# Attention output kept by features: row sums inverted compactly, spread by DMA and multiplied in by GpSimd

## The diff under test

The output blocks stay with features on partitions. After ScalarE has copied a block out of PSUM, SyncE gathers its four rows of sums onto 128 partitions of 16 elements, VectorE inverts them, SyncE stores the inverses to DRAM and loads them again, each head's row spread over 32 partitions, GpSimd multiplies the block by them, and SyncE stores it by features. The turn units and the transposes ahead of the output projection go, and with them the opening block's. The last block is divided in the phase by tokens.

```diff
+def gather_sums(m, eng, c):
+    eng.wait_ge(m.o_copied, c + 1)
+    for h in range(HG):
+        eng.dma_start(m.sums[32 * h:32 * h + 32, c % 2], m.o_raw[32 * h + DH:32 * h + DH + 1, c % O_RAWS].rearrange("p (q i) -> p q i", i=DH))\
+           .then_inc(m.sums_in[c % 2], 16)
+def invert_sums(m, dve, c):
+    dve.wait_ge(m.sums_in[c % 2], 16 * HG * (c // 2 + 1))
+    dve.reciprocal(m.sums[:, c % 2], m.sums[:, c % 2]).then_inc(m.inverted, 1)
+def store_inverses(m, eng, c):
+    eng.wait_ge(m.inverted, c + 1)
+    eng.dma_start(m.inverses[c].rearrange("h (q i) -> (h q) i", i=DH), m.sums[:, c % 2]).then_inc(m.inverses_out[c % 2], 16)
+def load_inverses(m, eng, c):
+    eng.wait_ge(m.inverses_out[c % 2], 16 * (c // 2 + 1))
+    for h in range(HG):
+        eng.dma_start(m.spread_inverses[32 * h:32 * h + 32, c % 2], m.inverses[c, h:h + 1].to_broadcast([32, BT]))\
+           .then_inc(m.inverses_in[c % 2], 16)
+def divide_rows(m, pool, c):
+    pool.wait_ge(m.inverses_in[c % 2], 16 * HG * (c // 2 + 1))
+    o = m.o_raw[:, c % O_RAWS]
+    pool.tensor_tensor(o, o, m.spread_inverses[:, c % 2], ALU.mult).then_inc(m.weighed_out, 1)
...
-TURN_LAG = WEIGH_LAG + OPENING + 6
+INVERT_LAG = 9
+DIVIDE_LAG = 24
...
-                last = ends[turned].jobs[-1] if turned < BLOCKS else None
-                if last and (not left or last.unit and at >= last.at + TURN_LAG):
-                    self.units.append(Unit(n, at, "turn", [], turned))
-                    turned += 1
-                elif left:
-                    shared = singles % 2 == 1 and jobs[taken].group.kind == "full"
...
+                shared = singles % 2 == 1 and jobs[taken].group.kind == "full"
...
+    def moves(self):
+        scored_at = [max(job.at for group in self.groups if group.block == block for job in group.jobs) for block in range(BLOCKS)]
+        moves = [(scored_at[b - 1], "queries", b + 1) for b in range(1, BLOCKS - 1)] + [(scored_at[BLOCKS - 2], "opening", 0)]
+        for c in range(BLOCKS - 1):
+            at = self.copied_at[c]
+            moves += [(at + 1, "gather_sums", c), (at + INVERT_LAG + 1, "store_inverses", c),
+                      (at + INVERT_LAG + 6, "load_inverses", c), (at + DIVIDE_LAG + 1, "store_rows", c)]
+        return [(kind, b) for _, kind, b in sorted(moves)]
...
+                def queries(b):
+                    load_next_q(b)
+                    g, j = divmod(b - 1, NB)
...
-                    if b == (NG - 1) * NB - 1:
+                    if b - 1 == (NG - 1) * NB - 1:
                         clear_slots(m, sp)
-                    if b == (NG - 1) * NB + 2:
+                    if b - 1 == (NG - 1) * NB + 2:
                         load_weights(m, sp)
...
-            def normalise(unit):
...
-                dve.reciprocal(recips.rearrange("p t h -> p (t h)"), turned[:, :, DH]).then_inc(recip_done, 1)
...
+                    for b in plan.inverted_after[unit.n]:
+                        invert_sums(m, dve, b)
...
-        def turn_attn(b):
...
         def attend_out(b):
-            pe.wait_ge(turn_taken[1], turns.through("attn", b))
-            rows_out("attend", b, attnT, m.w_o)
+            pe.wait_ge(m.attn_in[b % 2], 16 * (b // 2 + 1))
+            rows_out("attend", b, m.attnT[:, b % 2], m.w_o)
```

More of the change, by code:

```diff
@@ L36 @@
 BIG = 3e38
+PROB_BANKS = 21
+O_RAWS = 3
 Q_PART = [0, 0, 0, 1, 1, 1, 2, 2]
@@ L99, in allocate @@
     m.parts = scratch("parts_dram", [2, 3, D, T], BF16)
-    m.attn = scratch("attn_dram", [T, D])
+    m.attn = scratch("attn_dram", [D, T])
+    m.inverses = scratch("inverses_dram", [NG * NB, HG, BT])
     m.k_stack = m.arena[:, :].bitcast(BF16).rearrange("p (h t) -> p h t", h=NH)
@@ L117, in allocate @@
     m.x_again = [ctx.enter_context(nc.semaphore(f"x_again{i}")) for i in range(NB)]
-    m.attn_rows = Carver(m.arena2).take(2, TT, D)
+    m.attnT = Carver(m.arena2).take(2, KC, BT)
     m.q_in = [ctx.enter_context(nc.semaphore(f"q_in{i}")) for i in range(2)]
@@ L121, in allocate @@
     m.stored = [ctx.enter_context(nc.semaphore(f"stored{w}")) for w in range(4)]
-    m.o_stored = [ctx.enter_context(nc.semaphore(f"o_stored{i}")) for i in range(2)]
+    m.o_stored = [ctx.enter_context(nc.semaphore(f"o_stored{i}")) for i in range(O_RAWS)]
+    m.sums_in, m.inverses_out, m.inverses_in = ([ctx.enter_context(nc.semaphore(f"{name}{i}")) for i in range(2)]
+                                                for name in ("sums_in", "inverses_out", "inverses_in"))
+    m.o_copied, m.inverted, m.weighed_out = (ctx.enter_context(nc.semaphore(name)) for name in ("o_copied", "inverted", "weighed_out"))
+    a = Carver(m.arena, HG * T + BT + PROB_BANKS * BT)
+    m.o_raw = a.take(O_RAWS, BT)
+    m.spread_inverses = a.take(2, BT)
+    m.sums = a.take(2, DH)
     place_opening(m, ctx)
@@ L185, in place_opening @@
     a.take(KC, BT)
-    m.attnT_first = a.take(KC, BT)
+    a.take(KC, BT)
     m.xn_first = a.take(TT, D)
@@ L215, in load_attn @@
 def load_attn(m, eng, b):
-    eng.dma_start(m.attn_rows[:, b % 2], pick(m.attn.rearrange("(b t p) n -> p b t n", p=P, t=TT), b)).then_inc(m.attn_in[b % 2], 16)
+    eng.dma_start(m.attnT[:, b % 2], m.attn[:, b * BT:b * BT + BT].rearrange("(k p) n -> p k n", p=P)).then_inc(m.attn_in[b % 2], 16)
 def load_x_again(m, eng, b):
@@ L262, in widen_gates, with stored_through, wait_stored, store_rows @@
         pool.tensor_tensor(m.gates[:], m.gates[:], sign, ALU.mult).then_inc(widened, 1)
-def open_turn(m, pe, ps):
-    pe.wait_ge(m.attn_in[0], 16)
[L268 to L276, removed]
+def stored_through(c):
+    return 16 * HG * (c // O_RAWS + 1)
+def wait_stored(m, eng, c):
+    eng.wait_ge(m.o_stored[c % O_RAWS], stored_through(c))
+def gather_sums(m, eng, c):
[18 more added lines that the diff above has]
+    pool.tensor_tensor(o, o, m.spread_inverses[:, c % 2], ALU.mult).then_inc(m.weighed_out, 1)
+def store_rows(m, eng, c):
+    g, j = divmod(c, NB)
+    eng.wait_ge(m.weighed_out, c + 1)
+    for h in range(HG):
+        at = (g * HG + h) * DH
+        eng.dma_start(m.attn[at:at + DH, j * BT:j * BT + BT], m.o_raw[32 * h:32 * h + DH, c % O_RAWS]).then_inc(m.o_stored[c % O_RAWS], 16)
+def open_out(m, pe, ps):
+    pe.wait_ge(m.attn_in[0], 16)
     pe.wait_ge(m.w_o_scaled, 1)
@@ L281, in open_out @@
             for k in range(KC):
-                last = pe.matmul(ps[:, c, t * D:t * D + D], m.attnT_first[:, k, at:at + P], m.w_o[:, k], start=k == 0, stop=k == KC - 1)
+                last = pe.matmul(ps[:, c, t * D:t * D + D], m.attnT[:, 0, k, at:at + P], m.w_o[:, k], start=k == 0, stop=k == KC - 1)
         last.then_inc(m.out_made[c], 1)
[L286 to L291, removed]
 def open_norm(m, act):
@@ L779 @@
 SCORE_BANKS = 7
-PROB_BANKS = 21
 WEIGH_LAG = 10
 OPENING = 4
-TURN_LAG = WEIGH_LAG + OPENING + 6
-LEFT_AT = {"open_turn": 24, "open_out": 4}
+INVERT_LAG = 9
+DIVIDE_LAG = 24
+LEFT_AT = 4
+SCALE_AT = 24
 BLOCKS = NG * NB
@@ L840, with __init__ @@
 class Unit:
-    def __init__(self, n, at, kind, jobs, turned=None):
-        self.n, self.at, self.kind, self.jobs, self.turned = n, at, kind, jobs, turned
+    def __init__(self, n, at, kind, jobs):
+        self.n, self.at, self.kind, self.jobs = n, at, kind, jobs
         self.bank, self.slot = at % SCORE_BANKS, at % PROB_BANKS
@@ L863, in __init__ @@
         self.place_weighing()
+        self.place_division()
     def place_jobs(self):
         jobs = [job for group in self.groups for job in group.jobs]
[L869 to L872, removed]
+        n = at = taken = singles = 0
+        opened = False
+        while taken < len(jobs):
             left = len(jobs) - taken
             if n % 4 < 3:
-                if openings and left <= LEFT_AT[openings[0]]:
-                    self.units.append(Unit(n, at, openings.pop(0), []))
-                elif left:
+                if left <= LEFT_AT and not opened:
+                    self.units.append(Unit(n, at, "opening", []))
+                    opened = True
+                else:
                     self.units.append(Unit(n, at, "pair" if left > 1 else "single", jobs[taken:taken + 2]))
@@ L881, in place_jobs @@
             else:
-                last = ends[turned].jobs[-1] if turned < BLOCKS else None
-                if last and (not left or last.unit and at >= last.at + TURN_LAG):
-                    self.units.append(Unit(n, at, "turn", [], turned))
-                    turned += 1
-                elif left:
-                    shared = singles % 2 == 1 and jobs[taken].group.kind == "full"
-                    singles = 0 if shared else 1
-                    self.units.append(Unit(n, at, "shared" if shared else "single", jobs[taken:taken + 1]))
-                    taken += 1
+                shared = singles % 2 == 1 and jobs[taken].group.kind == "full"
+                singles = 0 if shared else 1
+                self.units.append(Unit(n, at, "shared" if shared else "single", jobs[taken:taken + 1]))
+                taken += 1
                 at += 1
```

(180 more changed lines are left out.)

## What the kernel has to compute

```python
scores = einsum('bhsd,bhtd->bhst', q, k) / sqrt(16.0)
scores = scores * tril(ones((S, S)))
scores = where(scores == 0.0, -inf, scores)
attn = softmax(scores, axis=-1)
out = einsum('bhst,bhtd->bhsd', attn, v)      # 16 heads x 16 features
x = x + ga * (out @ wo.T)
...                                           # token mixing, delta rule, mixture of experts
```

## The kernel as it stood

| What | Value |
|---|---|
| median of three runs | 2118.44 us (2116.19 to 2118.55) |
| profiled execution | 2118.2 us, span 2116.2 us |
| TensorE busy | 1929.1 us, 91% |
| VectorE busy | 1726.8 us, 82% |
| ScalarE busy | 1436.8 us, 68% |
| GpSimd busy | 942.0 us, 45% |
| from 440 to 640 us (attention) | VectorE 193.54, TensorE 180.73, ScalarE 179.59, GpSimd 72.53 us of 200 |
| from 1490 to 1600 us (by tokens) | TensorE 108.80, VectorE 95.86, ScalarE 54.06 us of 110 |
| clearing the slots | ten transfers of 1040 KB, median 25.4 us from issue to landing |

### Its profile

One profiled execution on the slowest core, in us unless ns is written; L12 is line 12 of the kernel. 1 busy time (PEld: TensorE's weight loads), 2 busy tenths in 40 slices (PEclk: granted clock), 3 DMA queues, 4 the chain that ended last, 5 costly groups with the idle time before them and its releaser, 6 DMA issues. The chain is left out here.

```text
span 2116.2 us, 30354 instructions
## 1 busy us (share of the span) xinstructions
PE 1929.1 (91%) x10299; PEld 824.6 (39%) x10427; DVE 1726.8 (82%) x2529; ACT 1436.8 (68%) x1953; POOL 942.0 (45%) x825
## 2 busy tenths in 40 slices
PE   7889999989999989999989999889999978999997
PEld 4442222222221222222222222366666544777775
DVE  6779999999999999999999999757888874443443
ACT  5768999988999988999989999646554521111111
POOL 4764454443334333444433344335665563434434
PEclk9999999999999999999999999999999988999999
DMA  6552120222212021215330010111000104444441
GB/s 211 197 176 46 26 37 17 33 49 46 33 23 33 1 59 35 33 23 153 105 99 14 13 36 23 47 41 39 31 31 11 50 31 135 118 116 101 117 112 25
DMA packets 119040, 133.74 MB, mean 63 GB/s; under 512 B 33498, under 2 KB 109107, under 8 KB 118193
## 3 DMA queue, kind: packets, MB, share of 16 engines
q1 hardware_dynamic: 104304, 117.86, 20.5%
q0 software_dynamic: 14592, 14.08, 3.7%
HBM read 96.85 MB, written 50.63 MB: 70 GB/s over the span
## 5 line engine op out<-in xcount | busy, mean ns | idle before, releaser
L2467 DVE SCALAR_TENSOR_TENSOR arena<-ps,arena 128x1024 f32<-128x1024 f32 (+1 forms) x1071 | 1147.1, 1138 | 42.9 <-ACT arena L2428 34.7
L2428 ACT ACTIVATE arena<-ps 128x1024 f32<-128x1024 f32 (+1 forms) x1194 | 1041.4, 935 | 111.0 <-PE ps L2362 97.7
L2362 PE MATMUL ps<-arena 128*128 128x512 bf16 (+3 forms) x2176 | 581.4, 365 | 104.8 <-DVE arena L2467 78.2
L2378 PE MATMUL ps<-arena,values 128*32 128x512 f32 (+3 forms) x4608 | 565.7, 568 | 7.7 <-ACT arena L2415 4.3
L2484 POOL TENSOR_SCALAR arena<-arena 128x512 f32<-128x512 f32 x123 | 236.1, 1920 | 499.2 <-ACT arena L2433 499.1
L2362 PEld LDWEIGHTS ps<-arena 128*128 128x128 bf16 x2304 | 155.0, 97 | 696.0 <-DVE arena L2467 533.0
L2193 POOL DMA_INDIRECT out<-values,slot_ids x80 | 124.1, 1551 | 213.4 <-DVE values L2063 187.2
L2378 PEld LDWEIGHTS ps<-arena,values 128*32 128x32 f32 x4608 | 94.0, 108 | 231.2 <-issue 185.9
L1763 ACT ACTIVATE arena<-ps 128x320 f32<-128x320 f32 x64 | 28.1, 438 | 227.5 <-PE ps L1573 227.5
L2502 POOL TENSOR_SCALAR_AFFINE_SELECT arena<-arena 128x512 f32<-128x512 f32 (+3 forms) x148 | 81.0, 573 | 211.1 <-DVE arena L2467 211.0
L2487 POOL TENSOR_TENSOR arena<-arena 128x512 f32<-128x512 f32 x123 | 157.1, 1277 | 10.3
(11 more groups left out here) (218 smaller groups left out, 1917.0 us busy)
## 6 DMA issues: line engine op xcount, KB each, us to landing
arena<-parts_dram SPq DMA_DIRECT2D x320, 64.0 KB, 2.3
parts_dram<-arena SPq DMA_DIRECT2D x32, 384.0 KB, 2.9
arena<-parts_dram SPq DMA_DIRECT2D x24, 512.0 KB, 7.2
arena<-in_gate_and_up SPq DMA_DIRECT2D x16, 704.0 KB, 4.2
slots_in_dram<-in_empty_slots SPq DMA_DIRECT2D x10, 1040.0 KB, 25.4
arena<-slots_in_dram SPq DMA_DIRECT2D x16, 650.0 KB, 4.8
arena<-in_L_attn_x SPq DMA_DIRECT2D x8, 512.0 KB, 4.1
arena<-in_rope SPq DMA_DIRECT2D x8, 512.0 KB, 4.5
```

The source lines that it names most:

```text
L2362: last = pe.matmul(ps_s[:, unit.bank + i, p.at:p.at + p.width], m.k_stack[:, group.g % 2 * HG + p.head, p.kt * P:p.kt * P + P], q_stack[:, ...
L2378: last = pe.matmul(ps_o[32 * p.head:32 * p.head + 32, p.w0:p.w0 + p.width], m.values_flat[:, at:at + 32], probs[:, job.at % PROB_BANKS, p. ...
L2428: act.activation(probs[:, unit.slot:unit.slot + n], ps_s[:, unit.bank:unit.bank + n], ACT.Exp, scale=1.0 / DH ** 0.5).then_inc(exped, 1)
L2467: dve.scalar_tensor_tensor(p, ps_s[:, unit.bank:unit.bank + n], 0.0, p, ALU.not_equal, ALU.mult).then_inc(bank, 1)
```

## Measured

Slower: a run takes 1.5% more time than it did.

The changed kernel takes 2148.89 us (median of four runs, 2146.52 to 2152.62) beside 2118.49 us for the kernel before on the same chip: 1.0151 times as long, 95% interval 1.0139 to 1.0163, so 30.4 us slower. The profiled execution has a span of 2145.8 us, 29.6 us more than before.

The account below looks back on a forecast made before the run. VectorE was taken to bound attention, TensorE long stretches of the phase by tokens. A gain of about 28 us against a loss of about 35 us summed to +7 us: 2125 us, range 2088 to 2142.

Parts of the forecast that it names:

- a gain of 28 us: Attention: 15 us from turns replaced by reciprocals, 6 us from masks; 6 us from fewer transposes, 3 us at attention's ends.
- a loss of 35 us: VectorE waiting for gathers: 30 us at block 22, about 5 us for another gather delayed by the weights.
- The main cause: Block 22's gather follows ten clearing transfers in SyncE's stream; VectorE stands from near 990 until 1020 us, 30 us.
- masks of pairs: VectorE in attention: about 13 pairs give way to 15 singles and 12 that GpSimd masks, another 6 us gained.
- 6 us for the reciprocals: VectorE in attention: 32 reciprocals, at most 0.246 us each, replace turns worth 21 us, leaving 15 us.
- a gather behind the loading of the weights: Weights issued during block 26 delay another gather, by about 5 us.
- the big stall: VectorE's wait for block 22's gather behind the clearing transfers, near 990 to 1020 us: 30 us.
- The forecast's other side: Small transfers pass the clearing ones, the stall vanishes, the 28 us gain stands: 2090 us; chance of faster 0.4.
- The phase by tokens: Phase bound by TensorE for long stretches: loses 56 transposes at 0.16 us, 9 us, of which 6 counted.
- the border between the phases: The ends of attention, without a last turn, give 3 us.

## Afterwards

### Why the prediction was right in its direction and wrong in its size

I forecast 2125 us, 7 us slower, from a gain of 28 us against a loss of 35 us. The kernel became 30.4 us slower, outside the range (2088 to 2142 us). The direction owes something to luck: gain and loss lay so near each other that I gave slower a chance of 0.5 and faster 0.4.

**The main cause was named: a wait of the bounding engine behind the clearing of the slots.** VectorE's masks set attention's pace, and the change makes VectorE wait, in order, for a gather that SyncE issues right after ten transfers of 1040 KB. Forecast 30 us, measured 32.6 us in one wait, with VectorE at 0.00 us busy from 989 to 1021 us. With only these ten transfers issued later, behind that block's store, the kernel took 2115.3 us, 33.6 us less. That one place in SyncE's order is thus more than the whole loss of 30.4 us.

**The gain was sized well.** Forecast 28 us. With all late gathers out of the way (clearing and weights moved, inversion and multiply five banks later) the kernel took 2093.5 us, 25 us less than before the change. There VectorE's masks, reciprocals and multiplies of attention take 20.5 us less than before, where 21 were forecast: 918 masks of pairs became 905, as forecast, and 153 of singles 167, and the turns' 21.5 us became 7.8 us of reciprocals. The forecast had set 6 us for the reciprocals, although 32 at 0.246 us are 7.9.

**The step that failed is the rest of the loss.** I counted about 5 us for a gather behind the loading of the weights, and nothing, without a reason, for the ordinary gathers of all other blocks. The gather behind the weights cost 11.3 us: SyncE needs 12 us to issue them, and the steps of the division queued behind them fall due in that time. With the weights moved as well the kernel took 12.7 us less, 2102.6 us. And nine gathers in the first 21 blocks were late by 0.6 to 3.3 us, 15.8 us in all. As the rows read, they come in the short blocks at the start of a group of heads, where loads, stores and gathers of several blocks meet in SyncE's order, or behind two 512 KB pieces of K. So the waits came to 59.7 us and not 35: what the first 22 blocks gained had been eaten before the big stall came, as both kernels finish scoring block 22 at 973.5 us. With the inversion five banks later, the waits left after both moves fell from 17.5 to 1.6 us and the kernel by a further 9.1 us: attention became 11.8 us shorter, the phase by tokens 2.4 us longer. Taken together the three edits removed 58.1 us of waits and gave back 55.4 us. The forecast had 2090 us for a kernel without the big stall alone; without it alone the kernel took 2115.3 us.

**What would have saved the forecast gain did not happen.** The forecast's other side was that small transfers pass the clearing and the stall vanishes. I thought that they do not because one queue serves its transfers in turn. With the clearing issued from ScalarE's queue instead, VectorE still waited 24.0 us for the gather and the kernel took 2148.7 us, as long as with the clearing in SyncE's queue. A place in one queue alone is not what delays small transfers: 10.4 MB fill the DMA engines for some 40 us, and loads of 64 KB that stood first in another queue took 25.5 us instead of 2.3.

**The phase by tokens** was to gain 6 us from 56 transposes less, and the border between the phases 3 us. The transposes fell from 248 in 37.8 us to 192 in 30.1 us. From the load of the first constant to the end, the phase took 757.0 us before, 751.4 us in the changed kernel and 754.5 us with all late gathers out of the way: 5.7 and 2.5 us less. Why the second kept less of it stays open. At the border, from the end of TensorE's last weighing to its first transposes, 6.8 us became 4.7 us.

### What to carry to other kernels

When a step is moved off the bounding engine but its result comes back to that engine through a transfer, look up what else the DMA engines and the issuing engine do at every such moment of the program: here one burst of 10.4 MB in 32 blocks cost 33.6 us, and one list of 22 issues (the weights) 12.7 us. A burst that nobody waits for belongs where no small transfer of the critical chain falls due behind it; another queue for it did not help. Small waits on the bounding engine add up, and a longer lag between a transfer and its use is a cheap way to be rid of them, as long as the buffers last: five banks more gave 9.1 us here.

### What was not expected of the hardware

A burst on one queue delays transfers of another: 64 KB loads of queries went from a median of 2.3 us to 25.5 us, and 512 KB pieces of K from 9.3 to 37.3 us, when ScalarE issued the clearing. The gather took 28.0 us there, beside 32.9 us behind the clearing in SyncE's own queue.

A stall of 32 us also leaves TensorE at a lower granted clock. It was 1.00 from 960 to 989 us, with TensorE busy for 26.68 of the 29 us. From 995 us on, with TensorE idle, it was 0.50, the lower of its two levels (1.2 of 2.4 GHz), and it was still 0.50 until 1027 us, with work going on again from 1021 us; from 1031 us it was 1.00. VectorE, which sets the pace there, was busy for 8.20 us from 1021 to 1031 us, against 9.69 us in the kernel before.
